# Spectral mixing with 64-column weight tiles, its real and imaginary halves added by the centring matmul

**Trace summary.** One profiled execution on the slowest core, in us unless ns is written; L12 is line 12 of the kernel. 1 busy time (PEld: TensorE's weight loads), 2 busy tenths in 40 slices (PEclk: granted clock), 3 DMA queues, 4 the chain that ended last, 5 costly groups with the idle time before them and its releaser, 6 DMA issues.

```text
span 7201.7 us, 169674 instructions
## 1 busy us (share of the span) xinstructions
PE 4954.2 (69%) x62188; PEld 3883.9 (54%) x62188; DVE 4194.6 (58%) x14117; ACT 3650.3 (51%) x8988; POOL 4079.4 (57%) x4100
## 2 busy tenths in 40 slices
PE   8787777777776777767777777767778677771111
PEld 7764666366664666456663666636665566631111
DVE  4346666666665665566665656666665656654431
ACT  4345544645565555645446445565556454572322
POOL 0002666656665665746666466656666466666775
PEclk9897877868886787867778687877888677785555
DMA  1001222111221111112121111211121122211111
GB/s 38 22 15 27 60 64 58 45 51 56 59 58 46 55 56 55 54 41 58 56 62 45 49 56 55 60 47 56 56 58 54 42 58 58 62 43 45 51 52 41
DMA packets 181053, 364.88 MB, mean 51 GB/s; under 512 B 87424, under 2 KB 89472, under 8 KB 179840
## 3 DMA queue, kind: packets, MB, share of 16 engines
q0 software_dynamic: 131072, 268.70, 13.5%
q1 hardware_dynamic: 49104, 84.75, 3.9%
HBM read 351.06 MB, written 2.10 MB: 49 GB/s over the span
## 4 chain that ended last, share of the span: by engine, by line
PE 37%; DVE 21%; issue 18%; POOL 12%; ACT 8%; DMA 2%; SPq 1%; DVEq 1%; ACTq 0%; POOLq 0%
POOL ffn L1048 12%; PE psum L422 8%; PE psum L310 4%; PE psum L294 2%; PE psum L405 2%; PE psum L342 2%; DVE ffn L1205 2%; PE psum L281 2%; DVE ffn L1308 2%; DVE pl L657 2%; PE psum L282 2%; PE psum L273 2%; ACT ffn L1158 2%; PE psum L434 2%; DVE yz L649 2%
## 5 line engine op out<-in xcount | busy, mean ns | idle before, releaser
L1048 POOL DMA_INDIRECT ffn<-in_kv,ffn x4096 | 4079.2, 996 | 3077.2 <-issue 1878.9
L1158 ACT ACTIVATE ffn<-ffn 128x128 f32<-128x128 f32 x4096 | 1296.0, 392 | 620.7 <-DMA ffn<-in_kv,ffn 620.0
L422 PE MATMUL psum<-xg,wm 32*32 32x16 f32 x36864 | 568.3, 207 | 458.8 <-issue 424.2
L422 PEld LDWEIGHTS psum<-xg,wm 32*32 32x32 f32 x36864 | 530.1, 145 | 502.1 <-issue 495.1
L618 DVE TENSOR_REDUCE ssq<-sq 128x16 f32<-128x512 f32 x640 | 437.2, 684 | 495.3 <-ACT yz L494 446.4
L281 PEld LDWEIGHTS psum<-wconv,h 128*128 128x128 f32 x4096 | 556.9, 208 | 286.4 <-ACT yz L494 200.4
L491 ACT ACTIVATE sq<-psum 128x512 f32<-128x512 f32 x640 | 379.6, 593 | 629.9 <-PE psum L282 229.0
L281 PE MATMUL psum<-wconv,h 128*128 128x128 f32 x4096 | 614.0, 297 | 121.2 <-ACT yz L494 120.8
L294 PE MATMUL psum<-cst,yz 128*128 128x128 f32 x2560 | 455.2, 306 | 290.2 <-DVE yz L649 231.1
L294 PEld LDWEIGHTS psum<-cst,yz 128*128 128x128 f32 x2560 | 320.7, 155 | 596.7 <-DVE yz L649 336.0
L310 PE MATMUL psum<-cst,pl 128*128 128x96 f32 x4096 | 617.7, 303 | 19.2 <-DVE pl L657 18.5
(11 more groups left out here) (146 smaller groups left out, 8618.1 us busy)
## 6 DMA issues: line engine op xcount, KB each, us to landing
wm<-in_modes SPq DMA_DIRECT2D x192, 384.0 KB
ffn<-in_kv,ffn POOLq DMA_INDIRECT x4096
tower<-pl SPq DMA_DIRECT2D x512, 2.0 KB
xg<-in_x SPq DMA_DIRECT2D x16, 192.0 KB
ffn<-in_consts SPq DMA_DIRECT2D x1, 1497.0 KB, 11.6
ffn<-tower SPq DMA_DIRECT2D x32, 32.0 KB
out<-ffn SPq DMA_DIRECT2D x32, 32.0 KB
cst<-in_consts SPq DMA_DIRECT2D x1, 786.0 KB, 4.4
```

The lines of the kernel that those rows point to most:

```text
L422: last = mm(out[rows, m * 16:(m + 1) * 16], wm[rows, w0 + ri * 32:w0 + (ri + 1) * 32], xs[rows, x0 + 16 * ri:x0 + 16 * ri + 16], start=(ri ...
L1048: self.nc.gpsimd.indirect_dma_start(out=self.gb[:, at:at + 128], out_offset=None, in_=self.d["kv"], in_offset=bass.IndirectOffsetOnAxis(ap ...
L1158: last = A(row, row, ACT.Identity, scale=self.wt[:, n * TOPK + k:n * TOPK + k + 1])
```

**Old kernel.**

- time, median of 3 runs: 7188.04 us (7183.36 to 7193.13)
- profiled execution: 7203.6 us, span 7201.7 us
- TensorE matmul / weight load busy: 69% / 54%
- VectorE / ScalarE / GpSimd busy: 58% / 51% / 57%
- mean granted TensorE clock: 0.764
- mix matmuls (L422): 36,864 records, first at 89.5 us, last at 6306.3 us

**Task.**

```python
def spectral_conv(x, w1, w2):
    x_ft = jnp.fft.rfft2(x)
    out_ft = out_ft.at[:, :, :M1, :M2].set(einsum('bixy,ioxy->boxy', x_ft[:, :, :M1, :M2], w1))
    out_ft = out_ft.at[:, :, -M1:, :M2].set(einsum('bixy,ioxy->boxy', x_ft[:, :, -M1:, :M2], w2))
    return jnp.fft.irfft2(out_ft, s=(h, w))
...
for i in range(LAYERS):                       # 4 layers, width 32, M1 = M2 = 12
    h = spectral_conv(h, w1[i], w2[i]) + einsum('bchw,oc->bohw', h, conv_w[i]) + conv_b[i]
    h = layer_norm(h, ln_g[i], ln_b[i])       # over the channels
    if i < LAYERS - 1: h = gelu(h)
...
h = layer_norm(h + attn(h)); h = layer_norm(h + ffn(h))
```

**Patch.** For each mode and ky one matmul replaces two: its 64 weight columns (those for the real and for the imaginary input) meet all 32 columns of the input, and no sum is formed in PSUM. Two ky share the 128 output partitions of a bank, the other two go to a second bank, so there are twelve outputs in place of six. Each bank is emptied by four copies of 32 partitions, which pick for the partitions of real weights one half of the columns and for those of imaginary weights the other. The centring matmul that follows has a 128 x 64 matrix that also adds the two halves; it is done four times an output, with 64 columns each, in place of twice with 128. The tile `m2` moves into `dk`.

```diff
-N_F3, N_MIX, N_TS, N_HI, N_T3 = 6, 6, 6, 6, 8
+N_F3, N_MIX, N_TS, N_HI, N_T3 = 6, 12, 6, 6, 8
+CHUNKS = N_MIX // 2
-MODE_SLOTS = {"f3": (2, 5), "mix": (1, 3, 5), ...}
+MODE_SLOTS = {"f3": (2, 5), "mix": (3, 7, 11), ...}
-    m2 = xg[:, 72 * 32:72 * 32 + 3 * 8 * 48]
+    m2 = dk[:, 0:6 * 8 * 48]
...
-            for n in range(N_MIX):
-                pe.wait_ge(s_w[n % 3], g * (LAYERS * 32) + st * 32 + 16 * (n // 3 + 1))
-                out, full = ring(n, A_MIX, B_MIX)
+            for c in range(CHUNKS):
+                pe.wait_ge(s_w[c % 3], g * (LAYERS * 32) + st * 32 + 16 * (c // 3 + 1))
+                (out0, full0), (out1, full1) = ring(2 * c, A_MIX, B_MIX), ring(2 * c + 1, A_MIX, B_MIX)
                 pe.nop(nofuse=True)
                 for m in range(CHUNK_MODES):
-                    w0 = (n % 3) * PIECE + m * 64
-                    x0 = (CHUNK_MODES * n + m) * 32
-                    for ri in range(2):
-                        for k in range(4):
-                            rows = slice(32 * k, 32 * k + 32)
-                            last = mm(out[rows, m * 16:(m + 1) * 16], wm[rows, w0 + ri * 32:w0 + (ri + 1) * 32],
-                                      xs[rows, x0 + 16 * ri:x0 + 16 * ri + 16], start=(ri == 0), stop=(ri == 1))
-                last.then_inc(full, 1)
+                    w0 = (c % 3) * PIECE + m * 64
+                    x0 = (CHUNK_MODES * c + m) * 32
+                    last = []
+                    for k in (0, 2, 1, 3):
+                        rows = slice(32 * k, 32 * k + 32)
+                        out = (out0, out1)[k // 2][64 * (k % 2):64 * (k % 2) + 64, m * 32:(m + 1) * 32]
+                        last.append(mm(out, wm[rows, w0:w0 + 64], xs[rows, x0:x0 + 32], start=True, stop=True))
+                last[2].then_inc(full0, 1)
+                last[3].then_inc(full1, 1)
...
             for n in range(N_TS):
                 out, full = ring(n, A_TS, B_TS)
-                for m in range(2):
-                    at = (n // 2) * 384 + (2 * (n % 2) + m) * 96
-                    last = mm(out[0:96, m * P:(m + 1) * P], m2[:, at:at + 96], cbd, start=True, stop=True)
+                for m in range(4):
+                    at = n * 384 + m * 96
+                    last = mm(out[0:96, m * 64:(m + 1) * 64], m2[:, at:at + 96], cbd2, start=True, stop=True)
...
             for n, src in even("mix", N_MIX, A_MIX):
-                done = A(mix_dst(m2, n), mix_src(src), ACT.Identity)
+                for part in range(4):
+                    done = A(mix_dst(m2, n, part), mix_src(src, part), ACT.Identity)
...
             for n, src in odd("mix", N_MIX, B_MIX):
-                V.tensor_copy(mix_dst(m2, n), mix_src(src)).then_inc(s_bD, 1)
+                for part in range(4):
+                    last = V.tensor_copy(mix_dst(m2, n, part), mix_src(src, part))
+                last.then_inc(s_bD, 1)
...
-def mix_src(bank):
-    return bank[:, 0:CHUNK_MODES * 16].rearrange("p (k r m) -> p k r m", k=CHUNK_MODES, r=2)
+def mix_src(bank, part):
+    half = part % 2
+    return bank[32 * part:32 * part + 32, 0:CHUNK_MODES * 32].rearrange(
+        "p (k v r m) -> p v k r m", k=CHUNK_MODES, v=2, r=2)[:, half]
...
+    cbd2 = np.kron(np.kron(np.eye(2), np.ones((2, 1))), np.eye(WIDTH) - 1.0 / WIDTH)
```

More of the change, by code:

```diff
@@ L54 @@
 PIECE = CHUNK_MODES * 64
-MODE_SLOTS = {"f3": (2, 5), "mix": (1, 3, 5), "ts": (5,), "hi": (2, 5), "t3": (3, 7)}
+MODE_SLOTS = {"f3": (2, 5), "mix": (3, 7, 11), "ts": (5,), "hi": (2, 5), "t3": (3, 7)}
 STEP_SLOTS = STEPS + LAG_W
@@ L117, in take @@
         return cst[:, off - n:off]
-    ident, fw, fh, fhi, fwi, cbd = take(128), take(96), take(96), take(256), take(256), take(128)
+    ident, fw, fh, fhi, fwi, cbd, cbd2 = (take(128), take(96), take(96), take(256), take(256), take(128),
+                                          take(64))
     convT, fc0T = h[:, 0:512], h[:, 512:544]
@@ L172, in piece @@
             sp.dma_start(wm[:, (k % 3) * PIECE:(k % 3 + 1) * PIECE],
-                         d["modes"][bass.ds(st * (N_MIX * P) + k * P, P), :]).then_inc(s_w[k % 3], 16)
+                         d["modes"][bass.ds(st * (CHUNKS * P) + k * P, P), :]).then_inc(s_w[k % 3], 16)
         def mixed(g, st, n):
[L177 to L182, removed]
+            sp.wait_ge(s_bF, g * B_GROUP + st * B_FWD + B_MIX + n + 1)
+            sp.nop(nofuse=True)
         def store_rows(g, n):
@@ L214, in tower @@
                         if name == "mix":
-                            for k in (n - 1, n):
+                            for k in (n // 2 - 1, n // 2):
                                 if k < 3:
@@ L411, in stage @@
             pe.wait_ge(s_bD, bb + B_MIX)
-            for n in range(N_MIX):
-                pe.wait_ge(s_w[n % 3], g * (LAYERS * 32) + st * 32 + 16 * (n // 3 + 1))
-                out, full = ring(n, A_MIX, B_MIX)
+            for c in range(CHUNKS):
+                pe.wait_ge(s_w[c % 3], g * (LAYERS * 32) + st * 32 + 16 * (c // 3 + 1))
+                (out0, full0), (out1, full1) = ring(2 * c, A_MIX, B_MIX), ring(2 * c + 1, A_MIX, B_MIX)
                 pe.nop(nofuse=True)
                 for m in range(CHUNK_MODES):
-                    w0 = (n % 3) * PIECE + m * 64
-                    x0 = (CHUNK_MODES * n + m) * 32
-                    for ri in range(2):
-                        for k in range(4):
-                            rows = slice(32 * k, 32 * k + 32)
-                            last = mm(out[rows, m * 16:(m + 1) * 16], wm[rows, w0 + ri * 32:w0 + (ri + 1) * 32],
-                                      xs[rows, x0 + 16 * ri:x0 + 16 * ri + 16], start=(ri == 0), stop=(ri == 1))
-                last.then_inc(full, 1)
-                if n in MODE_SLOTS["mix"]:
+                    w0 = (c % 3) * PIECE + m * 64
[7 more added lines that the diff above has]
+                last[3].then_inc(full1, 1)
+                if 2 * c + 1 in MODE_SLOTS["mix"]:
                     slot()
@@ L741, in f3_src, with mix_dst @@
     return bank[:, 0:384].rearrange("p (m z) -> p m z", m=4)
-def mix_dst(m2, n):
-    kyg, k12 = n // 2, n % 2
-    return m2[:, kyg * 384:(kyg + 1) * 384].rearrange("p (m k r) -> p k r m", m=8, k=24)[
+def mix_dst(m2, n, part):
+    pair, k12 = n // 4 * 2 + n % 2, n // 2 % 2
+    return m2[32 * part:32 * part + 32, pair * 384:(pair + 1) * 384].rearrange("p (m k r) -> p k r m", m=8, k=24)[
         :, CHUNK_MODES * k12:CHUNK_MODES * (k12 + 1)]
-def mix_src(bank):
-    return bank[:, 0:CHUNK_MODES * 16].rearrange("p (k r m) -> p k r m", k=CHUNK_MODES, r=2)
+def mix_src(bank, part):
+    half = part % 2
+    return bank[32 * part:32 * part + 32, 0:CHUNK_MODES * 32].rearrange(
+        "p (k v r m) -> p v k r m", k=CHUNK_MODES, v=2, r=2)[:, half]
 def ts_dst(ss, n):
-    kyg, g2 = n // 2, n % 2
-    return ss[:, kyg * 512:(kyg + 1) * 512].rearrange("p (k g c) -> p g k c", k=4, g=4)[:, 2 * g2:2 * g2 + 2]
+    return ss[:, n * 256:(n + 1) * 256].rearrange("p (k g c) -> p g k c", k=2, g=4)
 def ts_src(bank):
-    return bank[0:96, 0:256].rearrange("p (g k c) -> p g k c", g=2, k=4)
+    return bank[0:96, 0:256].rearrange("p (g k c) -> p g k c", g=4, k=2)
 def hi_dst(ci, n):
@@ L801, in dft_constants @@
     fwp[:, 0:48] = fw.reshape(P, 48)
-    return [ident, fwp, fh.reshape(P, 96), pad(fhi.reshape(96, 256), 256), pad(fwi.reshape(96, 256), 256), cbd]
+    return [ident, fwp, fh.reshape(P, 96), pad(fhi.reshape(96, 256), 256), pad(fwi.reshape(96, 256), 256), cbd, cbd2]
 def lay_out(a):
@@ L811, in lay_out @@
     w = w.reshape(2, LAYERS, WIDTH, WIDTH, NKX, 3, 4).transpose(1, 6, 2, 5, 4, 0, 3)
-    w = w.reshape(LAYERS, P, N_MIX, PIECE).transpose(0, 2, 1, 3)
+    w = w.reshape(LAYERS, P, CHUNKS, PIECE).transpose(0, 2, 1, 3)
     consts = [m.astype(f) for m in dft_constants()]
@@ L834, in lay_out @@
     return {"setup": np.concatenate([conv.reshape(P, 512), fc0.reshape(P, 32)], 1), "x": np.ascontiguousarray(x), "ones": np.ones((1, PX), f),
-            "ln": ln.reshape(STAGES * P, 4), "modes": np.ascontiguousarray(w).reshape(LAYERS * N_MIX * P, PIECE), "consts": np.concatenate(consts, 1)}
+            "ln": ln.reshape(STAGES * P, 4), "modes": np.ascontiguousarray(w).reshape(LAYERS * CHUNKS * P, PIECE), "consts": np.concatenate(consts, 1)}
 TILE = P
```

**Outcome.** Change in run time: -2.9%.

The changed kernel takes 6980.32 us (median of 4 runs, 6966.12 to 7006.26) against 7190.59 us, a ratio of 0.971 (95% interval 0.968 to 0.974): faster by 2.9%, some 210 us, where 323 us had been forecast. The span of the profiled execution falls from 7201.7 to 6980.0 us.

What follows compares the result with a forecast made beforehand. The prediction took TensorE's instruction issue to bound the mix: halving the pairs removes 16.1 us a stage, copies give back 3.5 and 1.5 us, centring perhaps 1 us, net about 10 us, 320 us in all: 6,865 us, range 6,700 to 7,020.

Steps and rivals of the forecast that it cites:

- The mix is bound by issue, 32 us a stage, and the change halves the pairs: Mix: TensorE waits on issue, 27.9 ns a pair, 32.1 us for 1,152 pairs a stage; pairs fall to 576.
- The pace of issue stays the limit, 27.9 ns a pair, 16.1 us: New mix: 576 pairs at the old issue pace take 16.1 us, removing 16.1 us a stage.
- The 32-row matmuls with 64 columns overlap: New mix: matmuls on different row strips overlap, as in the first dense layer, 647 ns each but 145 ns apiece.
- The rival by which they would run one after the other, 7,380 us: Mix: tiles sharing columns don't overlap, pairs take twice as long, copies and centring add 6 us a stage; slower given 0.05.
- The copies give back 3.5 us and 1.5 us a stage: Mix evictions, 6 copies become 48: 3.5 us for engines meeting feed-forward work at banks, 1.5 us for the last bank.
- The centring costs perhaps 1 us more, and the phases behind it stay as they are: Centring behind the mix: 48 records of half the columns replace 24, perhaps 1 us more as weights load twice.
- 320 us in all; the other stages stay as they are: Whole kernel: net about 10 us a stage, 320 us in all; last tower's tail and other stages unchanged.
- The sum: Whole kernel: 16.1 us removed a stage less copies and centring, net about 10 us, giving 6,865 us.

**Why the time fell, and by less than forecast.**

**The main cause.** The old mix waited for TensorE's instructions: 128 pairs of weight load and matmul, 256 instructions, ran in 1.9 us and then 1.5 to 2 us passed until the next 16 KB block of instructions was there. Halving the moving columns of the old mix, with the number of pairs kept, left the time where it was (ratio 1.000, 0.998 to 1.002). The change halves the pairs, and so the blocks, and the mix fell from 1096.0 to 769.9 us over the 32 stages. Of those 326 us, 154 us were given back by the two phases behind it: ts, the centring, went from 207.2 to 321.8 us and hi, the transform that follows it, from 253.5 to 292.9 us. With the old centring put back into the changed kernel (two matmuls of 128 columns an output in place of four of 64), they took 216.9 and 255.3 us, and the whole kernel 0.953 of the time before, 337 us less, where the change as made saved 210 us.

- *The mix is bound by issue, 32 us a stage, and the change halves the pairs.* Right. 34.2 us were measured in place of 32.1, as in later stages the phase also holds feed-forward matmuls; in the first four it took 30.5 to 32.8 us.
- *The pace of issue stays the limit, 27.9 ns a pair, 16.1 us.* The number held by luck. In the first stage, without feed-forward work, the new mix took 16.9 us, but 384 of its 576 pairs ran without a gap, at 27.2 ns each and a granted clock of 0.50. That is what the array itself needs there, by an estimate: 128 columns took 213 ns in the old centring at that clock, so 32 columns 53 ns, and two overlapping matmuls 27 ns each. Over the 32 stages "issue" fell from 424 to 22 us before the mix matmuls. Array and fetch (3.5 to 3.9 us for 128 pairs, 27 to 30 ns a pair) happen to stand at the same pace.
- *The 32-row matmuls with 64 columns overlap.* Right: at a granted clock of 1.00 the first 192 records of a mix cost 15.6 ns each, a little over half of the 27 ns that 32 columns would take alone (an estimate from the last records of the old centring, 128 columns in 109 ns at that clock). The rival by which they would run one after the other, 7,380 us, did not come about.
- *The copies give back 3.5 us and 1.5 us a stage.* Right in kind, a little high: one copy of 128 partitions a bank in place of four of 32 took 118 us from the mix, 3.7 us a stage, and 124 us from the time. The Trainium skill, TensorEngine Tiling (Array Packing), section PSUM Bottleneck, states that tiling speeds up TensorE and not the emptying of PSUM; the trace agrees: a copy took 0.48 to 0.49 us in both kernels, and with eight times as many ScalarE and VectorE are busy for some 12 of the 16.9 us of the new mix.
- *The centring costs perhaps 1 us more, and the phases behind it stay as they are.* This is the step that failed: ts took 3.6 us more a stage and hi another 1.2 us, 154 us in place of 32. The forecast saw that the weights are loaded twice as often, but put 1 us on it without a row for what a load takes. At a granted clock of 0.50 a record of 128 columns took 213 ns and covered the load of its 96 weight columns; one of 64 columns doesn't, and 48 loads now set the pace, 160 ns each. With 48 weight columns in place of 96, records and moving columns the same, the pace was 107 ns at that clock and ts 5.4 us in the stages without feed-forward work, in place of 8.5. Moreover, in the kernel before the granted clock rose from 0.50 to 1.00 during ts; with the new centring it stayed at 0.50 through ts in all 32 stages and rose in hi, whose unchanged 24 records then took 8.24 in place of 5.42 us in the first stage.
- *320 us in all; the other stages stay as they are.* By phases the gain is 326.1 - 114.6 - 39.4 = 172 us; another 50 us came from the rest of the kernel, mostly the pixel steps (4366.7 to 4319.2 us). These are the other side of the slow centring, not a gain of the mix: with the old centring put back the pixel steps took 4362.4 us, with half of the weight columns in the new one 4364.8 us. Behind the first stage of groups three to eight ScalarE waited 110.8 us for gathers before, 64.1 us in the changed kernel and 105.3 us with the old centring put back. That the gathers are the link is not isolated. So a faster centring is worth less than its phases show: put back, the old one won 142 us in ts and hi, but only 95 us of the span.
- *The sum.* Against the forecast of 323 us the centring fell short by 122 us and the mix by 29 us (326 in place of 355), and the rest added 50 us that had not been forecast, which makes the 222 us of the span (210 us by the medians). The range, 6,700 to 7,020 us, held 6,980 us by its width: the term of the centring was a fifth of what was measured.

**What to carry to other kernels.**

Where many tiny matmuls run in bursts of equal count with "issue" gaps between them, count instructions, not columns: merging matmuls pays there, halving their columns does not. Before a matmul is split into several with fewer moving columns, compare the load of its weights with the columns that are left: if the load is the longer, each part costs a whole load. And price the phase behind: here the granted clock in hi, itself unchanged, was 0.81 behind the new centring and 0.95 with the old one put back.

**What the runs showed of the hardware that had not been expected.**

- Instruction fetch of TensorE can be the limit: one 16 KB packet for every 128 pairs, 1.5 to 2 us of idle time each, 3.5 to 3.9 us from burst to burst. The queue that carries TensorE's instructions moved 8.49 MB before and 6.18 MB after:

```profile
q8 instruction: 518, 8.49, 0.5%
```

```profile
q8 instruction: 377, 6.18, 0.4%
```

- A record of 32 rows with 8 or with 16 moving columns cost the same 14.8 ns within a burst, at a granted clock of 0.50.
- A weight load of 128 rows by 96 columns paced matmuls of 64 columns at 160 ns at that clock; with 48 weight columns they ran at 107 ns, with 96 weight columns and 128 moving ones at 213 ns.
- A copy of 32 partitions by 192 elements took 487 ns on ScalarE and 478 ns on VectorE, that of 128 partitions 493 and 481 ns: cutting a copy by partitions made it no shorter.
